# Cross-attention queries by a seven-product block scheme instead of eight block products, in a decoder kernel on one core

## What was changed

For groups 2 to 7 the query tiles are replaced by Strassen's scheme in Winograd's form. The block matrix has the two heads of a pair, the two halves of the 512 input features, and the two halves of the tokens. A pair of heads takes seven block products of 256 features x 128 outputs x 512 tokens. Four sums of x blocks are made once, in groups 0 and 1, and are kept in `cTh`, `cTl`, which hold the context no longer needed. GpSimd makes four sums of weight blocks for each pair of heads in place in `raw`. VectorE adds the products up while it takes them out of PSUM; one of the seven goes out by ScalarE. The weights' chunk order and the order of loads change to fit. Groups 0 and 1 keep their tiles; three of group 1's move to other places in `wth` or to another step. Some semaphores are merged, with no change to what waits for what.

```diff
+WINO = 2
+SLICE = D // 2
+WINO_STEPS = [[], [(0, 1), (0, 2)], [(0, 6), (1, 1)], [(0, 7), (1, 6)], [(0, 4), (1, 7)], [(1, 2), (1, 4)],
+              [(0, 5), (1, 5)], [(0, 3)]]
+W_STEPS = [[(1, 1, 2), (1, 0, 3)], [(1, 0, 4), (1, 1, 3)], [(1, 1, 4)], [(1, 0, 5)], [(1, 1, 5)], [], [(2, 0, 1)],
+           [(2, 0, 2), (2, 1, 1)]]
+def products_at(g, b):
+    late = [(g, 1, 3)] if b == 0 and WINO <= g else []
+    return late + ([(g + 1, pair, m) for pair, m in WINO_STEPS[b]] if WINO <= g + 1 < GROUPS else [])
...
+def loads_behind(slot, b):
+    s = slot + 1
+    if SLOT_XATTN + WINO <= s < SLOT_MOE:
+        return [("tile", s, k) for k in {3: [1, 2], 4: [3, 4]}.get(b, [])]\
+            + [("out", s, k) for k in {4: [0], 5: [1, 2], 6: [3]}.get(b, [])]
+    return chunks_at(slot, b)
...
             def tiles_at(self, g, b):
                 now, then = ATTN_STEPS[b] if not self.cross else XATTN_STEPS[b]
+                if self.cross and g >= WINO:
+                    return []
+                if self.cross and g == WINO - 1:
+                    return [(g, t, 1) for t in (2, 3)] if b == 0 else []
...
+        def x_operand(m):
+            if m in (1, 2, 3):
+                half = slice(HALF, TOK) if m == 3 else slice(0, HALF)
+                c = 0 if m == 1 else 2
+                return [(xTh[:, c + k, half], xTl[:, c + k, half]) for k in range(2)]
+            n = {5: 0, 6: 1, 7: 2, 4: 3}[m]
+            return [(cTh[:, n, k * D:(k + 1) * D], cTl[:, n, k * D:(k + 1) * D]) for k in range(2)]
+
+        def q_product_pe(pe, product):
+            g, pair, m = product
+            i = PRODUCT[product]
+            if i >= 2:
+                pe.wait_ge(*q_evacuated(PRODUCTS[i - 2]))
...
+            bank, n = q_bank(product), W_SLICE[pair, m] * SLICE
+            for k, (xh, xl) in enumerate(x_operand(m)):
+                w = slice(n + k * P, n + (k + 1) * P)
+                mm = mm3(pe, bank, wth[:, w], wtl[:, w], xh, xl, k == 0, k == 1)
+            mm.then_inc(q_product, 1)
+
+        def q_product_act(act, product):
+            g, pair, m = product
+            if m != 1:
+                return
+            act.wait_ge(q_product, PRODUCT[product] + 1)
...
+            act.activation(m2[:, pair, :], q_bank(product), ACT.Copy).then_inc(q_by_act, 1)
+
+        def q_product_dve(dve, product):
+            g, pair, m = product
+            if m == 1:
+                return
...
+            dve.wait_ge(q_product, PRODUCT[product] + 1)
...
+            if m == 2:
+                op = dve.scalar_tensor_tensor(q[:, 0:HALF], bank, bias, p1, ALU.add, ALU.add)
+            if m == 6:
+                op = dve.tensor_tensor(p16, bank, p1, ALU.add)
+            if m == 7:
+                op = dve.tensor_tensor(p167, bank, p16, ALU.add)
+            if m == 4:
+                op = dve.scalar_tensor_tensor(next_q[:, 0:HALF], bank, next_bias, p167, ALU.add, ALU.add)
+            if m == 5:
+                dve.scalar_tensor_tensor(next_q[:, HALF:TOK], bank, next_bias, p167, ALU.add, ALU.add)
+                op = dve.tensor_tensor(p165, bank, p16, ALU.add)
+            if m == 3:
+                op = dve.scalar_tensor_tensor(q[:, HALF:TOK], bank, bias, p165, ALU.add, ALU.add)
+            op.then_inc(q_by_dve, 1)
...
+        def w_split_act(act, g, pair, op):
+            chunk = tile_chunk(xattn, g, 2 * pair + (op in (2, 4)))
+            m = CHUNK[chunk]
+            if op <= 2:
+                act.wait_ge(raw_in[m % RING], 16 * (m // RING + 1))
+            else:
+                act.wait_ge(*w_sums_done(g, pair, {3: 3, 4: 2, 5: 4}[op]))
+            act.wait_ge(*w_free(g, pair, op))
+            act.activation(w_home(wth, pair, op), w_raw(g, pair, op), ACT.Copy)\
+                .then_inc(w_hi if op <= 3 else raw_hi[m % RING], 1)
...
+        def w_sums_pool(pool, g, pair):
+            a, b = (raw_of(tile_chunk(xattn, g, 2 * pair + k)) for k in range(2))
+            a1, a2, b1, b2 = a[:, 0:SLICE], a[:, SLICE:D], b[:, 0:SLICE], b[:, SLICE:D]
+            pool.wait_ge(w_lo, w_place(g, pair, 2) + 1)
+            pool.tensor_tensor(b2, b1, b2, ALU.add).then_inc(w_sum, 1)
+            pool.wait_ge(*w_sums_done(g, pair, 1))
+            pool.tensor_tensor(b1, a1, b1, ALU.subtract).then_inc(w_sum, 1)
+            pool.wait_ge(*w_sums_done(g, pair, 2))
+            pool.tensor_tensor(a1, b2, a1, ALU.subtract).then_inc(w_sum, 1)
+            pool.wait_ge(*w_sums_done(g, pair, 3))
+            pool.tensor_tensor(a2, a2, a1, ALU.subtract).then_inc(w_sum, 1)
...
+        def xs_dve(dve, g, b):
+            if (g, b) == (0, 1):
+                xs_part(dve, sm, 0, 0)
...
+                xs_part(dve, m1, 0, 1)
+            if (g, b) == (0, 2):
+                dve.wait_ge(res_ready, BIASES[xattn.k] + B)
+                xs_part(dve, m2, 2, 1)
+                xs_less(dve, sm, m1, sm, 2)
+            if (g, b) == (0, 3):
+                xs_less(dve, m1, m2, m1, 4)
+                xs_less(dve, m2, m2, sm, 5)
+            if (g, b) == (0, 4):
+                xs_low(dve, 0, sm, 1)
+                dve.wait_ge(xs_lo, 1)
+                xs_part(dve, sm, 2, 0)
+            if (g, b) == (0, 5):
+                xs_low(dve, 2, m1, 2)
+                xs_low(dve, 1, m2, 3)
+            if (g, b) == (0, 6):
+                xs_less(dve, sm, sm, m2, 7)
+            if (g, b) == (1, 0):
+                xs_low(dve, 3, sm, 4)
...
@@ pe_steps (the lists of ScalarE and VectorE get their products at the same place)
                 for tile in G.tiles_at(g, b):
                     pe_tile(pe, G, tile)
+                if G.cross:
+                    for product in products_at(g, b):
+                        q_product_pe(pe, product)
@@ act_steps (ahead of the splits of the output weights)
+                if G.cross:
+                    xs_act(act, g, b)
+                    for weights in weights_at(g, b):
+                        w_split_act(act, *weights)
@@ pool_steps
+                if G.cross:
+                    for h, pair, op in weights_at(g, b):
+                        w_split_pool(pool, h, pair, op)
+                        if op == 2:
+                            w_sums_pool(pool, h, pair)
```

More of the change, by code:

```diff
@@ L73, with weights_at @@
                ([], [(1, 1)])]
+WINO = 2
+SLICE = D // 2
+WINO_STEPS = [[], [(0, 1), (0, 2)], [(0, 6), (1, 1)], [(0, 7), (1, 6)], [(0, 4), (1, 7)], [(1, 2), (1, 4)],
+              [(0, 5), (1, 5)], [(0, 3)]]
+W_SLICE = {(0, 1): 0, (0, 2): 1, (0, 4): 2, (0, 6): 3, (0, 7): 4, (0, 5): 5, (0, 3): 3,
+           (1, 1): 6, (1, 2): 7, (1, 4): 8, (1, 6): 9, (1, 7): 10, (1, 5): 11, (1, 3): 4}
+W_STEPS = [[(1, 1, 2), (1, 0, 3)], [(1, 0, 4), (1, 1, 3)], [(1, 1, 4)], [(1, 0, 5)], [(1, 1, 5)], [], [(2, 0, 1)],
+           [(2, 0, 2), (2, 1, 1)]]
+W_OPS = [(0, 1), (0, 2), (1, 1), (1, 2), (0, 3), (1, 3)]
+PLAIN_PLACE = [0, 1, 2, 3]
+LAST_PLAIN_PLACE = [REP, 1, REP + 1, 2]
+def products_at(g, b):
+    late = [(g, 1, 3)] if b == 0 and WINO <= g else []
+    return late + ([(g + 1, pair, m) for pair, m in WINO_STEPS[b]] if WINO <= g + 1 < GROUPS else [])
+PRODUCTS = [p for g in range(GROUPS) for b in range(B) for p in products_at(g, b)]
+PRODUCT = {p: i for i, p in enumerate(PRODUCTS)}
+def weights_at(g, b):
+    return [(g + ahead, pair, op) for ahead, pair, op in W_STEPS[b] if WINO <= g + ahead < GROUPS]
 def chunks_at(slot, b):
@@ L90, in chunks_at @@
         return keys + tiles(s, [b - 1] if 2 <= b < 6 else []) + outs(s, {4: [0], 5: [1], 6: [2], 7: [3]}.get(b, []))
+    if s < SLOT_XATTN + WINO:
+        return tiles(s, [b + 1]) if b < REP else outs(s, [b - REP])
     if s < SLOT_MOE:
-        return tiles(s, [b + 1]) if b < REP else outs(s, [b - REP])
+        return outs(s, {2: [0], 5: [1, 2], 6: [3]}.get(b, []))
     return tiles(s, [b] if b < 5 else []) + outs(s, {5: [0], 6: [1, 2], 7: [3]}.get(b, []))
@@ L111, in chunk_order @@
     for s in range(SLOT_ATTN, SLOT_MOE):
+        if SLOT_XATTN + WINO <= s + 1 < SLOT_MOE:
+            order += [("tile", s + 1, 1 + h) for h in range(REP)]
         for b in range(B):
@@ L208, in build @@
         u_kept = [sem(f"u_kept{s}") for s in range(STAGES)]
-        u_late_kept = [sem(f"u_late_kept{s}") for s in range(LATE_STAGES)]
         kt_in, vt_in = [sem(f"kt_in{h}") for h in range(2)], [sem(f"vt_in{h}") for h in range(2)]
@@ L255, in home @@
                 return Vh[:, h:h + HB, :], Vl[:, h:h + HB, :]
-            t = k - 1 if SLOT_XATTN <= s < SLOT_MOE else k
+            t = k if not SLOT_XATTN <= s < SLOT_MOE else LAST_PLAIN_PLACE[k - 1] if s == SLOT_XATTN + WINO - 1 else k - 1
             return wth[:, t * D:(t + 1) * D], wtl[:, t * D:(t + 1) * D]
@@ L329, in turn_pe @@
             if k == 5 and b < 2:
-                pe.wait_ge(*xattn.evacuated(xattn.every[b - 2]))
+                pe.wait_ge(*q_evacuated((GROUPS - 1, b, 3)))
             for c in range(NC):
@@ L636, in stage, with late_kept @@
```

(153 more changed lines are left out.)

3 lines of the change are left out of this document (1 added, 2 removed).

## The program it belongs to

```python
def _L1_xattn_ref(query, kv, Wq, bq, Wkv, bkv, Wo, bo):
    q = (query @ Wq + bq).reshape(B, L, NKV, G, HDIM)      # here B=8, L=128, NKV=8, G=4, HDIM=128
    k_, v_ = jnp.split(kv @ Wkv + bkv, 2, axis=-1)
    k = k_.reshape(B, Lk, NKV, HDIM)
    v = v_.reshape(B, Lk, NKV, HDIM)
    scores = jnp.einsum('blkgd,bmkd->bkglm', q, k) * scale
    attn = jax.nn.softmax(scores, axis=-1)
    o = jnp.einsum('bkglm,bmkd->blkgd', attn, v).reshape(B, L, NHEAD * HDIM)
    return o @ Wo + bo
```

## The kernel as it stood

| | before |
|---|---|
| time, median of 3 | 1349.31 us |
| the profiled execution: its time / its span | 1351.18 us / 1349.4 us |
| mean granted TensorE clock (share of full) | 0.994 |
| busy: TensorE matmul / its weight load | 1310.9 us (97%) / 1096.7 us (81%) |
| busy: VectorE / ScalarE / GpSimd | 748.7 (55%) / 594.6 (44%) / 557.4 us (41%) |
| chain that ended last: TensorE / VectorE / ScalarE | 93% / 4% / 2% |

### One profiled run, no edit

The page is one execution under the profiler, slowest core; times in us unless marked ns, Lnnn a source line. Parts: engine busy times, 40 slices in busy tenths (PEclk is TensorE's granted clock), DMA queues, the critical chain, the costliest instruction groups (busy, mean ns, idle before and its releaser), DMA issues.

```text
span 1349.4 us, 18478 instructions
## 1 busy us (share of the span) xinstructions
PE 1310.9 (97%) x6704; PEld 1096.7 (81%) x6704; DVE 748.7 (55%) x1422; ACT 594.6 (44%) x1744; POOL 557.4 (41%) x474
## 2 busy tenths in 40 slices
PE   7998999899999999999999999999999999999897
PEld 6877778788888888888888888888888888888676
DVE  4345240687777777777777544343434343434656
ACT  5445223244444444444444535545454545454510
POOL 4522323555555545555555443333333333333400
PEclk8999999999999999999999999999999999999999
DMA  6132124211111111111111321111112111111001
GB/s 224 55 111 85 48 78 164 63 48 47 40 48 41 54 40 47 40 47 40 48 39 46 113 69 48 47 56 47 56 47 66 53 55 48 55 48 55 16 1 63
DMA packets 56441, 80.81 MB, mean 60 GB/s; under 512 B 5024, under 2 KB 21664, under 8 KB 56352
## 3 DMA queue, kind: packets, MB, share of 16 engines
q1 hardware_dynamic: 56208, 79.38, 18.9%
q10 hardware_dynamic: 144, 0.26, 0.1%
HBM read 64.94 MB, written 14.68 MB: 59 GB/s over the span
## 4 chain that ended last, share of the span: by engine, by line
PE 93%; DVE 4%; ACT 2%; issue 1%; DMA 0%; POOL 0%; SPq 0%; DVEq 0%; ACTq 0%; POOLq 0%
PE ps L286 15%; PE ps L288 15%; PE ps L287 15%; PE ps L293 11%; PE ps L300 11%; PE ps L294 11%; PE ps L775 8%; PE ps L761 4%; PE ps L332 1%; DVE xTl L341 1%; PE ps L1337 1%; PE ps L1437 1%; DMA qT<-in_ctx 0%; ACT xTh L337 0%; DVE stats L368 0%
## 5 line engine op out<-in xcount | busy, mean ns | idle before, releaser
L286 PE MATMUL ps<-xTh,wtl 128*128 128x512 f32 (+2 forms) x616 | 252.3, 410 | 3.3 <-DVE xTl L341 3.3
L288 PE MATMUL ps<-xTh,wth 128*128 128x512 f32 (+2 forms) x616 | 241.6, 392 | 0.0
L287 PE MATMUL ps<-xTl,wth 128*128 128x512 f32 (+2 forms) x616 | 240.6, 391 | 0.0
L1049 DVE TENSOR_TENSOR x<-ps,x 128x512 f32<-128x512 f32 x128 | 88.4, 691 | 256.5 <-PE ps L300 256.5
L293 PE MATMUL ps<-wouth,OTh 128*128 128x512 f32 x528 | 206.6, 391 | 4.4 <-ACT OTh L909 2.3
L294 PE MATMUL ps<-woutl,OTh 128*128 128x512 f32 x528 | 206.0, 390 | 0.0
L1138 POOL TENSOR_TENSOR prob<-prob,rsum 128x512 f32<-128x512 f32 x128 | 133.2, 1041 | 157.1 <-DVE rsum L1067 157.1
L901 ACT ACTIVATE prob<-sm,nbias 128x128 f32<-128x128 f32 x256 | 99.8, 391 | 176.8 <-DVE nbias L1063 176.8
L276 POOL TENSOR_TENSOR woutl<-raw,wouth 128x512 fp32r<-128x512 f32 x88 | 113.1, 1287 | 108.6 <-ACT wouth L269 108.6
L901 ACT ACTIVATE prob<-ps,nbias 128x128 f32<-128x128 f32 x256 | 90.5, 366 | 137.6 <-DVE nbias L1063 137.6
L276 POOL TENSOR_TENSOR wtl<-raw,wth 128x512 fp32r<-128x512 f32 x87 | 111.7, 1284 | 94.6 <-ACT wth L269 94.6
(11 more groups left out here) (189 smaller groups left out, 2268.9 us busy)
## 6 DMA issues: line engine op xcount, KB each, us to landing
raw<-in_w_tile SPq DMA_DIRECT2D x91, 256.0 KB, 2.6
raw<-in_w_out SPq DMA_DIRECT2D x72, 256.0 KB, 2.6
v_kept<-qT SPq DMA_DIRECT2D x32, 256.0 KB, 2.1
VT<-v_kept SPq DMA_DIRECT2D x32, 256.0 KB, 3.6
raw<-in_w_val SPq DMA_DIRECT2D x16, 256.0 KB, 3.2
KT<-k_kept SPq DMA_DIRECT2D x16, 256.0 KB, 3.1
qT<-in_ctx SPq DMA_DIRECT2D x8, 256.0 KB, 6.1
x<-in_x SPq DMA_DIRECT2D x8, 256.0 KB, 6.1
```

What stands on the lines that cost most here:

```text
L286: pe.matmul(o, wl, xh, start=first, stop=False)
L287: pe.matmul(o, wh, xl, start=False, stop=False)
L288: return pe.matmul(o, wh, xh, start=False, stop=last)
L1049: dve.tensor_tensor(x[:, b, :], pY, x[:, b, :], ALU.add).then_inc(G.y_added, 1)
```

## On the chip

Run time went down by 1.1%.

| | before | after |
|---|---|---|
| time, median | 1349.49 us (4 runs) | 1335.12 us (4 runs, 1333.89 to 1336.48) |
| ratio after / before | | 0.9891, 95% interval 0.9878 to 0.9903 |
| the profiled execution: its time / its span | 1351.18 / 1349.4 us | 1336.17 / 1333.7 us |
| busy: TensorE matmul | 1310.9 us | 1295.1 us (97%) |
| busy: VectorE / ScalarE / GpSimd | 748.7 / 594.6 / 557.4 us | 818.0 (61%) / 587.1 (44%) / 621.5 us (47%) |

What follows compares the result with a forecast made beforehand. TensorE, busy 414.77 of 420 us in the second layer's second attention, was taken as the bound; 1349.3 - 16.5 (72 matmuls fewer) + 1 (given back) = 1333.8 us, between 1331.5 and 1338.5.

Steps and rivals of the forecast that it cites:

- The price of a matmul: Groups 2 to 7: 72 matmuls fewer on TensorE, at 0.228 to 0.237 us each, remove 16.4 to 17.1 us.
- What is given back: About 1 us returns for product starts (first matmul after the scores takes 0.31 us) and for waits in groups 0 and 1.
- The sums of x halves: Groups 0 and 1: 12 VectorE operations of twice 0.69 us add 16 us, up to 3 us in a 7.5 us step.
- Off the path: Per 60 us group, added work brings VectorE from 27 to about 37 us, ScalarE 31 to 28, GpSimd 21 to 30.
- The other side: ScalarE's splits wait, holding attention output back 0.4 us in each of 48 steps: 19 us, time 1352 us; slower 0.03.

## Review

### Why the prediction was right, and where its terms were off

The main cause of the measured gain is the 72 matmuls that TensorE no longer makes, in a stretch where nothing but TensorE sets the pace. From group 0's sixth sequence to group 7's first the kernel before took 382.34 us and the changed one 366.01 us. With the same number of matmuls left out of the old query tiles, and none of the change's additions, it took 366.02 us; with 72 matmuls put back into the changed kernel, all its additions kept, it took 382.34 us. So the gain is the count (72 matmuls at 0.227 us are 16.3 us, of which some 2 us are given back elsewhere), and in this stretch the extra work of the three other engines has a price of nothing.

**The price of a matmul.** The forecast had 0.228 to 0.237 us from start to start, and measured were 16.33 / 72 = 0.227 us: its 16.5 us was right to 0.2 us. The lengths in the records (391 ns) would have given 28 us, since matmuls overlap in them. The Trainium skill, "TensorE: Matmul & The Clock Gate", section "Back-to-back issue gap", gives about N/2.4 + 2.5 ns for an isolated gap, about 216 ns for 512 columns, and about 131 ns for a sustained stream of weight loads and matmuls. By these, 72 matmuls would be 15.5 us or 9.4 us, as estimates. The stream here, with a new weight load for each matmul, has 227 ns, nearer the isolated gap, and the trace decides.

**What is given back.** The forecast put 1 us on the starts of products and on waits in groups 0 and 1. The starts cost nothing: a step with two products of 6 matmuls takes 7.50 us as the step with a tile of 12 did. The sums of x halves cost 0.77 us, in one step of group 0 (8.25 us; 7.49 us with the sums left out). The term that the forecast missed is the last group: 0.95 us there, over four steps. These have no query tile, and what paces them is not TensorE but a loop of ScalarE and VectorE of 5.31 us, in which a weight split of 0.52 us stands. The kernel before met the same loop in the last two of the four. In the changed kernel, with less for TensorE to do just ahead, TensorE waited 1.3 us in the four, against 0.5 us before. With the splits moved out of the loop the four fell from 21.43 to 19.82 us. Together 1.7 us come back inside the span, not 1. Another 0.7 us come back outside the span, where no run shows a cause. That would make 13.9 us; 14.4 us were timed, with an interval from 13.1 to 16.5 us, and falls of the clock move single executions by more than this difference.

**Off the path.** The forecast said that the other engines have room, from their share of a group of 60 us: VectorE 37, ScalarE 28, GpSimd 30 us. As it stands this held: the other engines' work set no step of groups 1 to 6. But a share of a group was too weak a reason for GpSimd: a half-width operation took 0.74 us there and not half of 1.29 us, so that its added work was (621.5 - 557.4) / 6 = 10.7 us a group and not 9; and its sums stand ahead of the scaling of the probabilities, which was ready 0.56 us before TensorE turned them. With each of GpSimd's sums of weights made twice, and GpSimd busy for 48% of the span, one step of groups 2 to 6 went from 7.5 to 11.9 us, TensorE waited 2.6 us in it, and the kernel took 1362.75 us, slower than before. A share of the span tells nothing of this; the margin in the one tightest step does.

**The other side.** The forecast's strongest way to lose was that ScalarE's splits wait for GpSimd's sums and hold back the attention output, 0.4 us a step. No step of groups 1 to 6 is longer than before, and the one of 10.2 us ahead of them has 12 matmuls more, so that did not occur. A delay did come in group 0, where two high parts of x sums (2.02 us together, on ScalarE) stand ahead of the attention output, and VectorE's own x sums (1.22 and 2.20 us) ahead of its low part one step earlier. Left out together, they gave back 0.77 us; which of the two it was is not shown.

**What stays uncertain.** The timed medians move by a fall of TensorE's clock that costs about 1.6 us and comes in some executions and not in others (four runs of the changed kernel took 1333.9, 1334.1, 1336.2 and 1336.5 us). Whether each of the two upper ones had such a fall is shown for the 1336.2 us alone, which was the profiled one; the mean granted clocks of the four, 0.996 to 0.997, do not tell them apart. Open too are the 0.7 us by which the time of the changed kernel exceeds its span more than before.

### What to carry to other kernels

Where one engine is full over a whole stretch, price what is taken from it by the distance between starts in that stretch, not by durations, and count only up to where another loop takes over. For what is moved to engines that look half idle, find the step in which the new work stands ahead of something that the full engine waits for, and read its margin there: 0.56 us was left of a step of 6.1 us on an engine busy for 47%. A scheme that trades matmuls for additions pays only as long as those margins last.

### What the runs showed of the hardware

**A short wait can halve TensorE's clock.** After waits of 2.05 us (83 us into the changed kernel), 1.84 us (at 1266 us in the kernel before) and 2.6 us (GpSimd's sums made twice), 512-column matmuls started 0.43 us apart in place of 0.23, the lower of the two levels (1.2 and 2.4 GHz), for about 3 us. The same wait near 83 us left the clock at 1.00 in the profiled execution of the kernel before, and so did a wait of 2.04 us at 1258 us in the changed kernel, so it is not certain to happen. That the engine's clock has these two levels and follows how busy it has been is what the Trainium skill has in "TensorE: Matmul & The Clock Gate", section "What's actually happening"; the traces agree with it on the levels, and every fall named here came behind a wait. A wait here costs itself and up to 1.8 us more.

**VectorE's small scaling ends with GpSimd's operation.** The scaling of the 128x4 maxima takes 0.53 us in most steps, 0.39 to 0.48 us in some, 0.71 us in one and 0.19 us at 860.5 us. In each of the 51 cases between 899 and 1250 us of the changed kernel it ended 0.02 to 0.03 us after a GpSimd operation that was under way, as in this pair, where GpSimd's operation ends at 1107.98 us and VectorE's at 1108.00 us:

```profile
1107.24 0.74 POOL L950 TENSOR_TENSOR raw<-raw 128x256 f32<-128x256 f32 x1
...
1107.61 0.39 DVE L1333 TENSOR_SCALAR nbias<-nmax 128x4 f32<-128x4 f32 x1
```

The 0.99 us with the last group's splits early is the same: GpSimd's operation ended 0.03 us ahead of it. VectorE's operations that read PSUM (the maxima, the low parts) show no such end. The Trainium skill, "GPSIMD Engine Reference", section "1. Specifications", says that GpSimd shares its SBUF interfaces with VectorE, with contention for VectorE instructions in a 2-port mode or with two SBUF inputs; the ends agree with contention, but no run here took it away. In the last group's loop of 5.31 us it is some 0.35 us of each turn (0.54 - 0.19 us), an estimate.

**VectorE's large sums from two SBUF inputs are held too.** In the changed kernel a sum of 128x1024 elements took 1.22 us where GpSimd was idle as it began. Four of them began while a GpSimd operation of 1.29 us or more was under way, at 825.9, 827.4, 842.2 and 864.2 us. They took 1.57, 2.31, 2.20 and 1.68 us, and each ended 1.08 or 1.09 us after that operation:

```profile
841.98 1.31 POOL L315 TENSOR_TENSOR wtl<-raw,wth 128x512 fp32r<-128x512 f32 x1 [3.74 <-ACT wth L308]
...
842.18 2.20 DVE L961 TENSOR_TENSOR m<-m,sm 128x1024 f32<-128x1024 f32 x1
```

The forecast had taken 1.38 us for each, whatever GpSimd does.
